# Turning the four y columns into rows on TensorE, and one store in place of four

## The chip, the cores and the metric

The kernel runs on one core of a Trainium2 chip. The metric is the device time of one execution in microseconds (us); the median of the runs stands for the kernel.

## The reference, cut to what matters

A recommendation model's tower for 512 samples. Each sample looks up one row of 128 numbers in each of 26 tables; with its dense vector these make 27 vectors, whose 351 pairwise dot products, followed by the dense vector, go through three layers:

```python
combined = jnp.concatenate([sparse_x, dense_x[:, None, :]], axis=1)     # 512 x 27 x 128
interact = jnp.einsum('bfd,bgd->bfg', combined, combined)
z = interact[:, _TRIU_I, _TRIU_J]                                       # 512 x 351
h = jnp.concatenate([z, r_dense_x], axis=1)                             # 512 x 479
h = jnp.maximum(h @ W_top1 + b_top1, 0.0)                               # 512 x 512
h = jnp.maximum(h @ W_top2 + b_top2, 0.0)                               # 512 x 256
y = h @ W_top3                                                          # 512 x 1
```

## The kernel before

The 512 samples are four tiles of 128 (`TILES = 4`), a sample to a partition. Nineteen tables are gathered row by row (GpSimd, line 356); seven small ones are multiplied with one-hot matrices on TensorE (lines 592 and 594). A list of steps, `plan()`, written by hand, fixes the order of the work, and TensorE (PE), VectorE (DVE) and ScalarE (ACT) each walk the same list and take the steps that concern them. Semaphores join them: `wait_ge(sem, n)` holds an engine until the count is n, `.then_inc(sem, 1)` raises it when the instruction is done.

For each tile the PE transposes gathered rows (line 607), makes the dot products (line 628), DVE (line 282) and ACT (line 432) move them into `pairs`, ACT (line 440) and DVE (line 508) split them into a high and a low part, and the PE does layer 1 in three matmuls a chunk (lines 568, 569 and 572) into the PSUM bank `h_bank`. ACT applies the ReLU, the PE transposes h1 ("turn"), DVE copies it back, and the PE does layer 2 into `ht_bank`. DVE then computes max(h2, 0) * w3 and its sum over the row in one instruction, which leaves one column of `y`, a 128 x 4 tile in SBUF: column t holds the result of tile t (lines 538 and 550).

The last tile is cut finer, since nothing is left to do beside it: layer 1 in two halves (`last_layer1`), two half turns (`last_turn`, lines 667 and 544), the bias of layer 2 by a matmul with a row of ones (line 683), layer 2 in two halves (line 688), and DVE's sum (line 550) straight from the bank.

The sync engine's queue (SP) first issues all loads and then the stores of y, each behind the semaphore `y_done` of its column:

```python
for t in range(TILES - 1):
    sp.wait_ge(y_done, t + 1)
    sp.dma_start(out[t * P:(t + 1) * P, :], y[:, t:t + 1]).then_inc(y_out, 16)
sp.wait_ge(y_done, TILES)
sp.dma_start(out[(TILES - 1) * P:B, :], y[:, TILES - 1:TILES]).then_inc(y_out, 16)
sp.wait_ge(y_out, 16 * TILES)
```

A column of y lies in 128 partitions, 4 bytes in each, so one store is 128 pieces of 4 bytes; in `out` they are 512 bytes in a row. The last wait holds the program until all four have landed. `ident` is a 128 x 128 identity that GpSimd makes at the start.

Of the kernel before, what the change touches and what calls it, by code (L numbers as in the profile page):

```python
# [24 lines left out]
B, D, P = 512, 128, 128  # L25
TILES = B // P
# [46 lines left out]
def plan():  # L73

    transposes = [("transpose", t, g) for t in range(TILES) for g in range(len(GROUPS))]
    steps = []

    def take(n):


        for _ in range(n):
            steps.append(transposes.pop(0))
            if steps[-1][1] < TILES - 1 and steps[-1][2] == len(GROUPS) - 2:
                steps.append(transposes.pop(0))  # L90

    def weights(c):
        return [("weights_hi", c), ("weights_lo", c)]

    def dots(t, beside):

        for m in range(SPANS):
            steps.append(("dots", t, m))
            for step in beside[m]:
                take(1) if step == "take" else steps.append(step)  # L100
        steps.append(("split", t))

    for i in range(N_HOT):
        steps.append(("hot", i))

        if i in (2, 3):
            steps.append(("x_hi" if i == 2 else "x_slot", 0))
        if i >= N_HOT - 2:
            n = (i - N_HOT + 2) * W_EARLY // 2
            steps.extend(("weights_hi", c) for c in W_ORDER[n:n + W_EARLY // 2])  # L110
        steps.append(("hot_slot", i))
        take(1 if i >= 1 else 0)
    take(1)
    steps.extend([("pads", 0), ("x_lo", 0)])
    steps.extend(("weights_lo", c) for c in W_ORDER[:W_EARLY])
    dots(0, [weights(3), ["take"] + weights(4), weights(5), []])
    take(1)
    steps.append(("layer1", 0, 0))
    steps.extend(weights(6))
    steps.append(("layer1", 0, 1))  # L120
    take(1)
    steps.extend([("layer1", 0, 2), ("layer1", 0, 3)])
    dots(1, [[("turn", 0)], [], ["take"], []])
    steps.append(("layer2", 0))
    take(1)
    steps.extend([("layer1", 1, 0), ("layer1", 1, 1)])
    take(1)
    steps.append(("layer1", 1, 2))
    take(2)
    steps.append(("layer1", 1, 3))  # L130
    dots(2, [[("turn", 1)], [], ["take"], []])
    steps.append(("layer2", 1))
    take(1)
    steps.extend([("layer1", 2, 0), ("layer1", 2, 1)])
    take(1)
    steps.append(("layer1", 2, 2))
    take(1)
    steps.append(("layer1", 2, 3))
    take(2)
    steps.append(("turn", 2))  # L140
    dots(3, [[]] * SPANS)
    return steps + [("layer2", 2), ("last_layer1", 0), ("last_layer1", 1), ("last_turn", 0), ("last_bias", 0),
                    ("last_turn", 1), ("last_layer2", 0), ("last_layer2", 1)]


def dlrm_kernel(nc, ids, hot_ids, dense_t, tables, w_pairs, w_dense, w2, b2, w3, out):
# [4 lines left out]
    with ExitStack() as ctx:  # L151
        def sb(name, shape, dt=f32):
            return ctx.enter_context(nc.sbuf_tensor(name, shape, dt))
# [4 lines left out]
        def sem(name):  # L158
            return ctx.enter_context(nc.semaphore(name))
# [31 lines left out]
        h2 = sb("h2", [P, H2])  # L191
        h2_w3 = sb("h2_w3", [P, H2])
        y = sb("y", [P, TILES])
        ident = sb("ident", [P, P])
        one = sb("one", [1, P])

# [32 lines left out]
        h1_full, h1_done, h1t_full, h1t_done = sem("h1_full"), sem("h1_done"), sem("h1t_full"), sem("h1t_done")  # L229
        h2_full, h2_done, y_done = sem("h2_full"), sem("h2_done"), sem("y_done")  # L230
        one_done = sem("one_done")

        block = ctx.enter_context(nc.Block())

# [50 lines left out]
        @block.sync  # L285
        def _(sp):
            sp.dma_start(idx[:], ids).then_inc(ids_in, 16)

            def load_hot(i):
                if i >= IDB_RING:  # L290
                    for c in (CHUNKS[i - IDB_RING] - 2, CHUNKS[i - IDB_RING] - 1):
                        hots_built(sp, i - IDB_RING, c)
                sp.dma_start(hot_ids_b[:, i % IDB_RING, :],
                             hot_ids[i:i + 1, :].partition_broadcast(ROW_PARTS).rearrange("p o b -> p (o b)")
                             ).then_inc(hot_ids_in[i % IDB_RING], 16)
                if i >= TABLE_RING:
                    sp.wait_ge(table_lo_done, tables_split(i - TABLE_RING + 1))
                n = CHUNKS[i] * D
                src = tables[ONE_HOT[i]].rearrange("(p c) d -> p (c d)", p=ROW_PARTS)

                for lo, hi in ((0, 112), (112, ROW_PARTS)):
                    sp.dma_start(table_raw[lo:hi, i % TABLE_RING, 0:n], src[lo:hi, :]  # L302
                                 ).then_inc(table_in[i % TABLE_RING], 16)

            for i in range(TABLE_RING):
                load_hot(i)
            sp.dma_start(x_t[:], dense_t).then_inc(x_in, 16)
            for i in range(TABLE_RING, N_HOT):
                load_hot(i)

            def load_weights(chunks):
                for c in chunks:
                    src = w_pairs[:, c * H1:(c + 1) * H1] if c < QCOLS else w_dense
                    sp.dma_start(w1_raw[:, W_PLACES[c], :], src).then_inc(w1_in[c], 16)

            load_weights([QCOLS])
            sp.wait_ge(table_lo_done, tables_split(N_HOT - 1))
            load_weights([0, 1])  # L320
            for i, chunks in ((N_HOT - 3, [2]), (N_HOT - 2, [3]), (N_HOT - 1, [4, 5, 6])):
                if i == N_HOT - 1:
                    sp.wait_ge(table_lo_done, tables_split(N_HOT))
                for c in (CHUNKS[i] - 2, CHUNKS[i] - 1):
                    hots_built(sp, i, c)
                load_weights(chunks)
            sp.dma_start(w2_sb[:], w2.rearrange("(c p) n -> p c n", p=P)).then_inc(w2_in, 16)
            sp.dma_start(b2_b[:], b2.partition_broadcast(P).rearrange("p o n -> p (o n)")).then_inc(b2_in, 16)
            sp.dma_start(w3_b[:], w3.partition_broadcast(P).rearrange("p o n -> p (o n)")).then_inc(w3_in, 16)

            for t in range(TILES - 1):
                sp.wait_ge(y_done, t + 1)
                sp.dma_start(out[t * P:(t + 1) * P, :], y[:, t:t + 1]).then_inc(y_out, 16)
            sp.wait_ge(y_done, TILES)
            sp.dma_start(out[(TILES - 1) * P:B, :], y[:, TILES - 1:TILES]).then_inc(y_out, 16)
            sp.wait_ge(y_out, 16 * TILES)

        @block.gpsimd
        def _(pool):
# [120 lines left out]
        def _(dve):  # L460
# [14 lines left out]
            for step in STEPS:  # L475
# [46 lines left out]
                elif kind == "turn":  # L522

                    dve.wait_ge(h1t_full, i + 1)
                    if i >= 2:
                        dve.wait_ge(h2_full, i - 1)
                    dve.tensor_copy(h1_t[:, i % 2, :], ht_bank[:]).then_inc(h1t_done, 1)
                elif kind == "layer2":

                    if i == 0:  # L530
                        dve.wait_ge(b2_in, 16)
                        dve.wait_ge(w3_in, 16)
                    dve.wait_ge(h2_full, i + 1)
                    if i >= 1:
                        dve.wait_ge(y_done, i)
                    dve.tensor_tensor(h2[:], ht_bank[:, 0:H2], b2_b[:], ALU.add).then_inc(h2_done, 1)
                    dve.wait_ge(h2_done, i + 1)
                    dve.scalar_tensor_tensor(out=h2_w3[:], in0=h2[:], scalar=0.0, in1=w3_b[:], op0=ALU.max,
                                             op1=ALU.mult, accum_out=y[:, i:i + 1]).then_inc(y_done, 1)
                elif kind == "last_turn":  # L540

                    dve.wait_ge(h1t_full, TILES + i)
                    dve.wait_ge(h2_full, TILES - 2)
                    dve.tensor_copy(h1_t[:, (TILES - 1) % 2, i * HALF:(i + 1) * HALF],
                                    ht_halves[i][:, 0:HALF]).then_inc(h1t_done, 1)
                elif kind == "last_layer2" and i == 1:

                    dve.wait_ge(h2_full, TILES)
                    dve.wait_ge(y_done, TILES - 1)
                    dve.scalar_tensor_tensor(out=h2_w3[:], in0=ht_bank[:, 0:H2], scalar=0.0, in1=w3_b[:],  # L550
                                             op0=ALU.max, op1=ALU.mult,
                                             accum_out=y[:, TILES - 1:TILES]).then_inc(y_done, 1)

        @block.tensor
        def _(pe):
# [22 lines left out]
            for step in STEPS:  # L578
# [105 lines left out]
                elif kind == "last_layer2":  # L684
# [4 lines left out]
                                         w2_sb[:, c, :], start=False, stop=(c == H1 // P - 1))  # L689
                    if i == 1:  # L690
                        last.then_inc(h2_full, 1)


def pair_row(f, g):
# [38 lines left out]
```

## Time and profile before

| | |
|---|---|
| median of 3 runs | 144.75 us (144.38 to 146.44) |
| profiled execution: span from the first to the last instruction | 139.7 us |
| its own time | not listed apart from its span; the median lies 5.05 us above the span |
| PE busy | 108.3 us (78%) |
| ACT busy | 89.3 us (64%) |
| GpSimd busy | 80.8 us (58%) |
| DVE busy | 79.6 us (57%) |
| granted TensorE clock, mean | 0.945 |

The profile is of one execution. "Busy" is the share of the span in which an engine executes; several work at once, so the shares don't add up to 100%. A chain of waits follows the work back from what ended last. Time to landing is counted from the start of a DMA's issue to the moment at which its semaphore is full.

### The profile page before, as it was taken

The numbers are of one execution on the slowest core, as the hardware profiler recorded it, in microseconds if no ns is written. First come the engines' busy times: TensorE is split into PE (matmuls) and PEld (weight loads), VectorE is DVE, ScalarE is ACT, GpSimd is POOL, SyncE is SP. The second block draws the span as 40 slices with busy tenths as digits, with TensorE's granted clock in tenths as the row PEclk, the third lists the DMA queues.
The fourth block names the chain that finished last, engine by engine and source line by source line (L and its number), as shares of the span: only waits on it lengthen the run. The fifth ranks groups of instructions, "written<-read, shape, count | busy, mean of one in ns | idle before, by whom it ended". The sixth has DMA issues, their size and how long they took to land.

```text
span 139.7 us, 1982 instructions
## 1 busy us (share of the span) xinstructions
PE 108.3 (78%) x639; PEld 91.5 (65%) x639; DVE 79.6 (57%) x226; ACT 89.3 (64%) x210; POOL 80.8 (58%) x83
## 2 busy tenths in 40 slices
PE   5709974796895989663999999799989889899400
PEld 5607654584583879543789977599868679798200
DVE  6064648959757966798207966029962168851200
ACT  4060527989949998997517997749995669921000
POOL 4787787878877897877877777777772000000000
PEclk9965899999999999999599999999999999999975
DMA  3897675766894479211112221442111000000000
GB/s 73 225 221 215 174 215 148 211 196 180 208 294 142 128 214 267 91 52 43 52 42 56 56 56 55 42 53 63 55 50 33 0 0 5 0 0 0 0 0 0
DMA packets 7262, 13.69 MB, mean 98 GB/s; under 512 B 2366, under 2 KB 3134, under 8 KB 7252
## 3 DMA queue, kind: packets, MB, share of 16 engines
q1 hardware_dynamic: 4820, 8.58, 22.4%
q0 software_dynamic: 2432, 4.99, 14.2%
q8 instruction: 5, 0.08, 0.3%
q14 instruction: 5, 0.04, 0.1%
HBM read 13.56 MB, written 0.00 MB: 97 GB/s over the span
## 4 chain that ended last, share of the span: by engine, by line
PE 39%; DMA 21%; ACT 17%; issue 8%; DVE 6%; SPq 2%; ACTq 0%; DVEq 0%
DMA arrivals<-tbl 21%; PE dot_span L628 14%; ACT pairs L432 10%; PE h_bank L568 5%; PE h_bank L572 5%; PE h_bank L569 5%; DVE pairs L282 4%; PE slot_bank L607 3%; ACT combined_t L421 3%; PE h_bank L592 1%; PE h_bank L594 1%; ACT table_hi L369 1%; PE ht_bank L688 1%; DVE table_lo L470 1%; SPq L302 1%
## 5 line engine op out<-in xcount | busy, mean ns | idle before, releaser
L356 POOL DMA_INDIRECT gathered<-tbl,idx x76 | 80.0, 1052 | 24.1 <-issue 22.9
L282 DVE COPY pairs<-dot_span 27x56 f32<-27x56 f32 (+1 forms) x128 | 31.0, 242 | 17.8 <-PE dot_span L628 15.9
L432 ACT ACTIVATE pairs<-dot_span 27x56 f32<-27x56 f32 (+1 forms) x128 | 32.7, 256 | 6.5 <-PE dot_span L628 4.8
L628 PE MATMUL dot_span<-combined_t 128*128 128x104 f32 x256 | 31.4, 276 | 3.0 <-DVE pairs L282 1.3
L628 PEld LDWEIGHTS dot_span<-combined_t 128*128 128x128 f32 x256 | 29.8, 192 | 5.0 <-DVE pairs L282 3.9
L421 ACT ACTIVATE combined_t<-slot_bank 128x512 f32<-128x512 f32 (+2 forms) x24 | 20.5, 897 | 5.0 <-PE slot_bank L607 4.8
L486 DVE TENSOR_SCALAR one_hot<-arrivals,row_numbers 125x512 fp32r<-125x512 int32 x49 | 20.2, 481 | 3.2 <-DMA arrivals<-hot_ids 3.2
L592 PE MATMUL h_bank<-one_hot,table_hi 125*128 125x512 f32 x32 | 14.5, 452 | 5.8 <-DVE table_lo L470 4.3
L470 DVE TENSOR_TENSOR table_lo<-arrivals,table_hi 125x1024 fp32r<-125x1024 f32 (+1 forms) x8 | 8.7, 1098 | 11.9 <-ACT table_hi L369 9.2
L568 PE MATMUL h_bank<-w_hi,pairs_hi 128*128 128x512 f32 (+1 forms) x28 | 11.5, 411 | 5.1 <-issue 3.7
L592 PE MATMUL ht_bank<-one_hot,table_hi 125*128 125x512 f32 x24 | 10.0, 415 | 5.8 <-ACT one_hot L386 5.5
L594 PE MATMUL h_bank<-one_hot,table_lo 125*128 125x512 f32 x32 | 13.7, 429 | 0.0
L369 ACT ACTIVATE table_hi<-arrivals 125x1024 fp32r<-125x1024 f32 (+1 forms) x8 | 7.5, 951 | 8.7 <-DMA arrivals<-tbl 8.7
L607 PE MATMUL slot_bank<-ident,gathered 128*128 128x128 f32 x76 | 11.8, 279 | 0.9 <-ACT combined_t L421 0.9
L592 PEld LDWEIGHTS h_bank<-one_hot,table_hi 125*128 125x128 f32 x32 | 6.8, 213 | 8.2 <-DVE table_lo L470 4.6
L607 PEld LDWEIGHTS slot_bank<-ident,gathered 128*128 128x128 f32 x76 | 9.6, 145 | 3.1 <-ACT combined_t L421 1.1
L572 PE MATMUL h_bank<-w_hi,pairs_lo 128*128 128x512 f32 (+1 forms) x28 | 11.0, 392 | 0.0
L569 PE MATMUL h_bank<-w_lo,pairs_hi 128*128 128x512 f32 (+1 forms) x28 | 10.8, 385 | 0.0
L568 PEld LDWEIGHTS h_bank<-w_hi,pairs_hi 128*128 128x128 f32 x28 | 5.6, 201 | 7.1 <-issue 5.8
L592 PEld LDWEIGHTS ht_bank<-one_hot,table_hi 125*128 125x128 f32 x24 | 4.5, 188 | 8.2 <-ACT one_hot L386 6.8
L594 PE MATMUL ht_bank<-one_hot,table_lo 125*128 125x512 f32 x24 | 9.4, 391 | 0.0
L508 DVE TENSOR_TENSOR pairs_lo<-pairs,pairs_hi 128x128 fp32r<-128x128 f32 (+2 forms) x12 | 5.6, 470 | 3.7 <-ACT pairs_hi L440 3.3
(70 smaller groups left out, 117.2 us busy)
## 6 DMA issues: line engine op xcount, KB each, us to landing
arrivals<-tbl SPq DMA_DIRECT2D x7, 448.0 KB
arrivals<-w_pairs SPq DMA_DIRECT2D x7, 256.0 KB, 4.7
arrivals<-hot_ids SPq DMA_DIRECT2D x7, 250.0 KB
gathered<-tbl,idx POOLq DMA_INDIRECT x76, 3.6
w_sb<-w SPq DMA_DIRECT2D x1, 512.0 KB, 5.8
arrivals<-tbl SPq DMA_DIRECT2D x7, 52.0 KB
x_t<-dense_t SPq DMA_DIRECT2D x1, 256.0 KB, 11.3
arrivals<-w_dense SPq DMA_DIRECT2D x1, 256.0 KB, 7.8
```

What stands on the lines that cost most here:

```text
L282: last = copy(dst, src)
L356: pool.indirect_dma_start(gathered[:, t % GATHER_RING, n, :], None, tables[GATHERED[n]], bass.IndirectOffsetOnAxis(ap=idx[:, at:at + 1], a ...
L421: act.activation(combined_t[:, i, :, :, lo:hi].rearrange("p k j g -> p g j k"), slot_banks[n % 2][:, 0:g * P].rearrange("p (g j k) -> p g ...
L432: move_dots(lambda d, a: act.activation(d, a, ACT.Copy), i, m, (2, 3)).then_inc(moved_act, 1)
L486: dve.tensor_scalar(one_hot[:, n % HOT_RING, :], hot_ids_b[:, i % IDB_RING, :], row_numbers[CHUNKS[i]][:, c:c + 1], None, ALU.is_equal).th ...
L568: pe.matmul(to, hi, w1_hi[:, c, lo_col:hi_col], start=(n == 0), stop=False)
L569: pe.matmul(to, hi, w1_lo[:, c, lo_col:hi_col], start=False, stop=False)
L572: last = pe.matmul(to, lo, w1_hi[:, c, lo_col:hi_col], start=False, stop=(n == len(parts) - 1))
L592: pe.matmul(bank[:], table_hi[:, r, c * D:(c + 1) * D], one_hot[:, m % HOT_RING, :], start=(c == 0), stop=False)
L594: last = pe.matmul(bank[:], table_lo[:, r, c * D:(c + 1) * D], one_hot[:, m % HOT_RING, :], start=False, stop=(c == CHUNKS[i] - 1))
L607: last = pe.transpose(bank[:, m * P:(m + 1) * P], gathered[:, i % GATHER_RING, lo + m, :], ident[:])
L628: last = pe.matmul(dot_spans[n % 2][:, at:at + QUADS * COLS], combined_t[:, i, k].rearrange("p j s -> p (j s)"), combined_t[:, i, k, :, 1: ...
```

## The change

The four stores of SP go. A step `y_rows` is appended to the plan. In it the PE waits for all four columns of y (`y_done`) and for the last ReLU's read of `h_bank` (`h1_done`), and multiplies y by the identity, which puts column t of y into partition t of `h_bank`, 128 numbers in a row. DVE copies the four rows into a new SBUF tile `y_rows` (4 x 128), and SP stores that tile by one DMA. A row of y_rows is 512 bytes and goes to 512 contiguous bytes of `out`: four pieces.

```diff
@@ plan()
-                    ("last_turn", 1), ("last_layer2", 0), ("last_layer2", 1)]
+                    ("last_turn", 1), ("last_layer2", 0), ("last_layer2", 1), ("y_rows", 0)]
@@ dlrm_kernel(...)
         y = sb("y", [P, TILES])
+        y_rows = sb("y_rows", [TILES, P])
...
+        y_turned, y_rows_done = sem("y_turned"), sem("y_rows_done")
@@ SP
-            for t in range(TILES - 1):
-                sp.wait_ge(y_done, t + 1)
-                sp.dma_start(out[t * P:(t + 1) * P, :], y[:, t:t + 1]).then_inc(y_out, 16)
-            sp.wait_ge(y_done, TILES)
-            sp.dma_start(out[(TILES - 1) * P:B, :], y[:, TILES - 1:TILES]).then_inc(y_out, 16)
-            sp.wait_ge(y_out, 16 * TILES)
+            sp.wait_ge(y_rows_done, 1)
+            sp.dma_start(out.rearrange("(t p) o -> t (p o)", p=P), y_rows[:]).then_inc(y_out, 16)
+            sp.wait_ge(y_out, 16)
@@ DVE
+                elif kind == "y_rows":
+
+                    dve.wait_ge(y_turned, 1)
+                    dve.tensor_copy(y_rows[:], h_bank[0:TILES, 0:P]).then_inc(y_rows_done, 1)
@@ PE
+                elif kind == "y_rows":
+
+                    pe.wait_ge(y_done, TILES)
+                    pe.wait_ge(h1_done, TILES + 1)
+                    pe.matmul(h_bank[0:TILES, 0:P], y[:], ident[:], start=True, stop=True).then_inc(y_turned, 1)
```

The end of SP's queue in the kernel before (a row is the line, the operation, the tile written and read, and partitions x elements of the SBUF side):

```order
L327 DMA w_sb<-w 128x4x256
L328 DMA b_b<-b 128x256
L329 DMA w_b<-w 128x256
L333 DMA out<-y 128x1 x3
L335 DMA out<-y 128x1
```

The same end in the changed kernel, whose line numbers are one or two higher there:

```order
L329 DMA w_sb<-w 128x4x256
L330 DMA b_b<-b 128x256
L331 DMA w_b<-w 128x256
L334 DMA out<-y_rows 4x128
L151 UNCONDITIONAL_BRANCH
```

The four stores have become one, of four rows, and it is the last instruction of the queue. The end of the PE's program in the changed kernel:

```order
L670 MATMUL slot_bank<-ident,h 128x128 x2
L686 MATMUL ht_bank<-b_b,one 128x256
L670 MATMUL dot_span<-ident,h 128x128 x2
L691 MATMUL ht_bank<-w_sb,h_t 128x256 x4
L699 MATMUL h_bank<-ident,y 4x128
```

Only the last row is new; what stands ahead of it is in the order of before.

## Rows read from the trace of the kernel before

**Rows 1.** Chain of waits, in order of time: start us, us, what.

```profile
121.59 0.32 ACT pairs_hi L440
121.95 0.39 PE h_bank L568
...
128.05 0.63 PE ht_bank L683 x2
128.68 0.37 PE dot_span L667 x2
129.04 1.74 PE ht_bank L688 x8
130.79 0.02 issue
130.81 0.42 DVE h_w L550
131.23 0.01 DVEq L151
```

**Rows 2.** Timeline of the last microseconds: start us, us, instruction, [idle before].

```profile
128.88 1.89 PE L688 MATMUL ht_bank<-w_sb,h_t 128*128 128x256 f32 x8
...
130.81 0.42 DVE L550 SCALAR_TENSOR_TENSOR h_w<-ht_bank,w_b 128x256 f32<-128x256 f32 x1 [1.30 <-PE ht_bank L688]
131.16 0.08 DVE L550 DVE_READ_ACCUMULATOR h_w<-ht_bank,w_b 128x1 f32 x1
131.27 0.33 SPq L335 DMA_DIRECT2D out<-y  x1
```

**Rows 3.** Waits of SyncE's queue: us in total, times, longest us.

```profile
SPq L333 <- DVE h_w L538: 72.3, 3, 35.1
...
SPq L151 <- DMA out<-y: 7.7, 1, 7.7
SPq L335 <- DVE h_w L550: 6.5, 1, 6.5
```

**Rows 4.** The closing instructions: duration ns, first and last start us.

```profile
L151 SPq COMPARE_BRANCH  x1: 33/33/33, 139.3 to 139.3; - x1
...
L151 SPq EVENT_SEMAPHORE  x1: 17/17/17, 139.6 to 139.6; - x1
...
L151 DVEq EVENT_SEMAPHORE  x1: 21/21/21, 139.7 to 139.7; - x1
```

**Rows 5.** Stretches after the last issue: length, busy, then PEclk, DMA share, GB/s.

```profile
131.60:132.00 0.40, 0.00 (x0) 0.00 (x0) 0.00 (x0) 0.00 (x0) 0.00 (x0) 1.00 0.00 0
132.00:132.40 0.40, 0.00 (x0) 0.00 (x0) 0.00 (x0) 0.00 (x0) 0.00 (x0) 1.00 0.19 1
132.40:132.80 0.40, 0.00 (x0) 0.00 (x0) 0.00 (x0) 0.00 (x0) 0.00 (x0) 1.00 0.00 0
132.80:133.20 0.40, 0.00 (x0) 0.00 (x0) 0.00 (x0) 0.00 (x0) 0.00 (x0) 1.00 0.00 0
133.20:133.60 0.40, 0.00 (x0) 0.00 (x0) 0.00 (x0) 0.00 (x0) 0.00 (x0) 1.00 0.00 0
133.60:134.00 0.40, 0.00 (x0) 0.00 (x0) 0.00 (x0) 0.00 (x0) 0.00 (x0) 1.00 0.00 0
134.00:136.00 2.00, 0.00 (x0) 0.00 (x0) 0.00 (x0) 0.00 (x0) 0.00 (x0) 0.62 0.00 0
136.00:139.70 3.70, 0.00 (x0) 0.00 (x0) 0.00 (x0) 0.00 (x0) 0.00 (x0) 0.50 0.00 0
```

**Rows 6.** The stores of y: issue ns, starts; landing of all four; of the last.

```profile
L333 SPq DMA_DIRECT2D out<-y x3: 333/344/348, 86.5 to 124.4; - x3
...
DMA to landing us min/median/max: 6.7/7.2/8.0
...
105.83 0.34 SPq L333 DMA_DIRECT2D out<-y  x1
...
DMA to landing us min/median/max: 8.0/8.0/8.0
```

**Rows 7.** Waits of all engines, 84 to 119 us, the longest and GpSimd's.

```profile
DVE pairs L282 <- PE dot_span L628: 8.5, 3, 6.9
POOL gathered L356 <- issue: 5.2, 17, 0.3
```

**Rows 8.** Timeline of the last turn and the bias matmul.

```profile
127.98 0.29 PEld L683 LDWEIGHTS ht_bank<-b_b,one 1*128 1x128 f32 x2 [0.17 <-issue]
127.98 0.70 PE L683 MATMUL ht_bank<-b_b,one 1*128 1x256 f32 x2
...
128.60 0.20 PEld L667 LDWEIGHTS dot_span<-ident,h 128*128 128x128 f32 x2 [0.33 <-ACT h L456]
128.61 0.44 PE L667 MATMUL dot_span<-ident,h 128*128 128x128 f32 x2
...
129.08 0.42 DVE L544 COPY h_t<-dot_span 128x256 f32<-128x256 f32 x1 [0.57 <-PE dot_span L667]
```

**Rows 9.** DVE copies out of PSUM by shape, 119 to 140 us: busy, mean ns.

```profile
L282 DVE COPY pairs<-dot_span 27x56 f32<-27x56 f32 x7 | 1.7, 247 | 0.1
...
L544 DVE COPY h_t<-dot_span 128x256 f32<-128x256 f32 x1 | 0.4, 425 | 0.6 <-PE dot_span L667 0.6
```

**Rows 10.** DMA issues: count, KB each, median us to landing.

```profile
gathered<-tbl,idx POOLq DMA_INDIRECT x76, 3.6
...
idx<-ids SPq DMA_DIRECT2D x1, 52.0 KB, 1.8
```

## The prediction, made before the changed kernel ran

> **What bounds the kernel now.** I read the chain of waits from its last piece backwards, then the instructions of the last microseconds, then what SyncE waits for at the very end, since a change of the last store can matter only there. The chain closes with layer 2 of the last tile on TensorE (the PE) and the sum over w3 on VectorE (DVE) [rows 1]. The reader should see that this chain stops at 131.2 us, while the span is 139.7 us: the last 8.5 us hold no computing at all. The timeline gives the hand-over. The last DVE operation starts at 130.81, its read of the accumulator ends at 131.24, and SyncE issues the last store at 131.27 [rows 2]. After that only one wait is left, SyncE's for that store, 7.7 us long [rows 3]. From issue to landing the store takes 8.0 us, so it lands at 131.27 + 8.0 = 139.27; the closing branch and semaphores start at 139.3 and the last are at 139.7, which is 0.4 us more [rows 4]. Each microsecond between 131.24 and 139.3 is a microsecond of the whole. All else that this change touches earlier than 131.24 has to be shown to matter before it counts.
>
> **Where the 8 us go.** The store moves 128 pieces of 4 bytes. By stretches of time the DMA engines are busy 19% of 132.0 to 132.4 and of no other slice up to 139.7 [rows 5]: the pieces have left about 1 us after the issue, and almost 7 us pass in which no engine moves anything, though the store hasn't landed. So the price isn't bytes, nor the issue (333 ns), but the time until writes that have been sent count as landed. All four stores of y cost this: 6.7 us at least, 7.2 the median, 8.0 the last [rows 6]. They are the program's only writes to memory off the core, so no row shows a store of another shape, and what the new store takes is the one large unknown.
>
> **What the change removes.** (a) The last store's 8.0 us. (b) The three earlier stores, issued at 86.5, 105.8 and 124.4. SyncE has nothing else to do then; its waits for them (72.3 us in all) are for DVE's y, and nothing is queued behind them but the next store [rows 3, 6]. What they could have disturbed is the row gathers, as long as these run. Between 84 and 119 us no engine's wait of the listing is for a DMA; the longest are DVE's for the dot products and GpSimd's are issue time of 0.3 each [rows 7]. I cost (b) at nothing: PE, DVE and ScalarE work hides it.
>
> **What it adds, all of it behind y's last column, in series.**
> 1. The PE has been idle since layer 2 and stands at its wait for y. Where a semaphore releases it elsewhere, it starts 0.04 us after (ScalarE's 0.32 us piece of the chain from 121.59 ends at 121.91, the PE begins at 121.95) [rows 1]. The second new wait, for the last h1, was met long before. 0.04 us. Nothing is queued behind either on the PE.
> 2. One matmul: y (128x4) as the stationary side, the identity (128 columns) streamed, into h_bank[0:4, 0:128]. The plain fp32 matmuls of this kernel are recorded twice (4 matmuls of layer 2 as x8, the one bias matmul as x2), the transposes once [rows 2, 8]. So I expect two records of 128 columns. The nearest rows: two transposes of 128 columns each take from the weight load at 128.60 until DVE starts to copy them at 129.08, 0.48 us; the bias matmul, two records of 256 columns, takes from 127.98 to 128.68, 0.70 us, with other work at its end [rows 8]. Our two records have the columns of the first. Taken 0.48, with 0.3 and 0.7 as the ends. The granted clock is 1.00, the 2.4 GHz level, up to 134 [rows 5], so the pause before it doesn't slow it.
> 3. DVE copies 4x128 from PSUM. What sets the price is the length of the row: 56 elements take 247 ns, 256 take 425 [rows 9], which is 0.89 ns an element; at 128 this gives 247 + 72 x 0.89 = 311 ns. Taken 0.30, ends 0.25 and 0.42.
> 4. SyncE's reaction and issue are there before as well (0.03 and 0.33 us) and count in neither sum.
> Sum 0.04 + 0.48 + 0.30 = 0.82, ends 0.6 and 1.2. Nothing hides it.
>
> **What the new store takes.** It has 4 pieces of 512 bytes. From above: the stores of 128 pieces of 4 bytes took 6.7 to 8.0 [rows 6]. From below: the load of `ids`, 128 pieces of 416 bytes and 52 KB, landed in 1.8 us from its issue on an idle chip. Between them the gathers, 128 pieces of 512 bytes each, landed in 3.6 us as a median, through GpSimd's queue and among other traffic [rows 10]. I take 2.0, near the lowest row. Reason: about 0.9 us of any of it lies between issue and packets (131.27 to a little over 132 [rows 5]); what is left, some 7 us, is waited for by 128 writes that all fall in the same 512 bytes. If they are finished one after another, a piece costs 7 / 128 = 0.055 us, four cost 0.2; if each of 16 engines finishes its own eight in turn, a piece costs 7 / 8 = 0.9. The sums are 0.9 + 0.2 = 1.1 and 0.9 + 0.9 = 1.8, and the shortest landing that the trace shows is 1.8 too. Its range is 1.8 to 3.6.
>
> A rule speaks against this. The Trainium skill, "DMA: Bandwidth & Descriptors", section "Anatomy of one DMA — SWDGE (gpsimd) path", puts a DMA at a fixed 2.0 us or so plus bytes over bandwidth, most of it the wait for the write receipt, and constant. The trace disagrees for the store before: 8.0 us for 512 bytes. By that rule the number of pieces would be free, and the change would pay its 0.8 us for nothing. Read for the new store alone, the rule would put it at 2.0 us, an estimate from that page that comes to the same total as mine. The same page (section "Why a DMA increments its semaphore by 16 and not by 1") says that a DMA whose slowest dimension has four rows runs on at most four engines; no row here shows that, and for 2 KB I let it change nothing.
>
> **The sum.** 139.7 - 8.0 + 2.0 + 0.8 = 134.5 us for the span. The profiled execution's own time isn't listed apart from its span; the median of the runs, 144.75, lies 5.05 above the span, which I keep as what lies around it. 134.5 + 5.05 = 139.55; predicted 139.5, 3.6% below the median. The runs of before spread from 144.38 to 146.44.
>
> **Rivals.**
> - *A store pays a fixed wait.* If the 7 us behind the packets are the price of any write off the core and don't depend on its pieces, the landing stays at 7.2 to 8.0 and TensorE's and DVE's 0.8 (at most 1.2) come on top: 144.75 + 0.8 = 145.6, up to 146.0. This is the slower end; it decides from a landing of 8.0 - 0.8 = 7.2 us upwards. For it: all four stores cost about the same, with and without gathers around them. Against it: they are all of one shape, and the loads with a wait of the same kind land in 1.8 [rows 10]. Chance 7%.
> - *Half-way.* Pieces matter, but a write has a long wait of its own, or four 512-byte pieces on few engines take as long as a gather or longer: landing 3.6 to 6, time 144.75 - 8.0 + 3.6 + 0.8 = 141.1, up to 143.5. For it: the 3.6 of the gathers [rows 10], and no write in the trace below 6.7. Against: the gathers go through another queue with 32 times the pieces. Chance 15%.
> - *The store isn't four pieces.* If the program cut it into 4-byte elements after all, the landing would stay and the time be 145.6 again. The order of SyncE's queue shows one store of 4x128 from y_rows, with rows contiguous on both sides; 1%.
> - *The early stores had cost something.* Then their absence brings up to a few tenths more, 139.2. Nothing in [rows 7] speaks for it; 3%, inside the range.
>
> **How the numbers follow.** Forecast, landing 1.8 to 3.6 us: 74%, from 144.75 - 8.0 + 1.8 + 0.6 = 139.15 to 144.75 - 8.0 + 3.6 + 1.2 = 141.55. The runs of a kernel differ by tenths (144.38 against 144.75), and the last store of the median run may have landed in the 7.2 of the other stores instead of 8.0, which makes the gain 0.8 smaller. So the range is 138.7 to 141.9; it leaves out the upper part of the half-way case and the fixed wait, some 15% together. About 2% is what a measurement of this kernel can tell from no change: that is 141.85 and 147.6. Faster by over 2%: forecast, the early stores and half of half-way, 85%. Within 2%: the rest of half-way and the fixed wait, 13%. Slower by over 2%: it needs a fixed wait and over 2 us in the tail besides, 2%.
>
> **What the changed profile would show.** The last store issued at 132.1 (131.27 + 0.82), its landing near 2 us and no other store; two PE records on h_bank from y of together 0.4 to 0.5 us; a DVE copy of 0.3; SyncE's last wait under 2 us instead of 7.7; everything up to 131.2 as before. The prediction is wrong if the new store lands in over 3.6 us, if the PE takes over 1 us to turn four columns, or if the chain of waits before 131.2 moves.

## The result, and the profile after

| | before | changed |
|---|---|---|
| median | 144.56 us (143.51 to 146.44, 4 runs) | 137.61 us (137.04 to 141.22, 4 runs) |
| ratio to before, 95% interval | | 0.9577 (0.9517 to 0.9636) |
| the same two kernels, another chip | 144.92 us (11 runs) | 136.99 us (6 runs), ratio 0.9476 (0.9423 to 0.9529) |
| profiled span | 139.7 us | 135.2 us |

The change makes the kernel 4 to 5% faster. The forecast was 139.5 us, with 138.7 as its lowest; the gain is larger than that. Some executions of either kernel fall into a slower state: medians and ranges are given over all runs, while ratios, and differences in us between two kernels, leave those executions out.

The end of the changed kernel, its timeline (start us, us, instruction, [idle before]):

```profile
132.45 0.42 DVE L549 SCALAR_TENSOR_TENSOR h_w<-ht_bank,w_b 128x256 f32<-128x256 f32 x1 [1.30 <-PE ht_bank L691]
132.80 0.08 DVE L549 DVE_READ_ACCUMULATOR h_w<-ht_bank,w_b 128x1 f32 x1
132.94 0.09 PEld L699 LDWEIGHTS h_bank<-ident,y 128*4 128x4 f32 x2 [0.93 <-DVE h_w L549]
132.94 0.38 PE L699 MATMUL h_bank<-ident,y 128*4 128x128 f32 x2 [0.53 <-DVE h_w L549]
133.36 0.28 DVE L555 COPY y_rows<-h_bank 4x128 f32<-4x128 f32 x1 [0.47 <-PE h_bank L699]
133.66 0.29 SPq L334 DMA_DIRECT2D out<-y_rows  x1
```

It answers to [rows 2]. From the end of the accumulator's read (132.80 + 0.08 = 132.88) to the issue of the store (133.66) pass 0.78 us; in the kernel before that hand-over took 0.03, so 0.75 is new. SyncE's wait that answers to the 7.7 us of [rows 3], and its closing branch, which answers to [rows 4]:

```profile
SPq L151 <- DMA out<-y_rows: 0.9, 1, 0.9
```

```profile
L151 SPq COMPARE_BRANCH  x1: 33/33/33, 134.9 to 134.9; - x1
```

The store issued at 133.66 is waited for until 134.9: 1.2 us, where the old one took 8.0. From the last sum's end to the end of the span it is 135.2 - 132.88 = 2.3 us, before 139.7 - 131.24 = 8.5. So the tail gave 6.15 us. The profiled span fell by 4.5 only, as the last sum comes 1.65 us later than in the profiled execution of before (132.88 against 131.24). This part of the program was expected to stay as it was. DVE's sums of tiles 0, 1 and 2 show where the difference arises, before:

```profile
86.02 0.43 DVE L538 SCALAR_TENSOR_TENSOR h_w<-h,w_b 128x256 f32<-128x256 f32 x1
105.37 0.42 DVE L538 SCALAR_TENSOR_TENSOR h_w<-h,w_b 128x256 f32<-128x256 f32 x1
123.94 0.42 DVE L538 SCALAR_TENSOR_TENSOR h_w<-h,w_b 128x256 f32<-128x256 f32 x1
```

and in the changed kernel:

```profile
87.60 0.43 DVE L537 SCALAR_TENSOR_TENSOR h_w<-h,w_b 128x256 f32<-128x256 f32 x1
106.97 0.42 DVE L537 SCALAR_TENSOR_TENSOR h_w<-h,w_b 128x256 f32<-128x256 f32 x1
125.56 0.42 DVE L537 SCALAR_TENSOR_TENSOR h_w<-h,w_b 128x256 f32<-128x256 f32 x1
```

The first sum is 1.6 us later already, ahead of any store of y; from there the two keep step (19.4 and 18.6 us from sum to sum). In the traces of all runs together the first sum comes anywhere from 85.6 to 90.0, with and without early stores. So this shift varies from execution to execution and isn't the change's doing; what makes it vary stays open.

Left to explain are the time around the span and the size of the gain. The changed kernel's four runs list time and span each (137.04 and 135.2, 137.29 and 135.5, 141.22 and 139.4, 137.93 and 136.1): always 1.8 us apart, not 5.05. And the gain in time is some 7 us, where the tail gave 6.15.

### The profile page after: what moved, and what is told of

It is laid out like the page before. It is cut to its first block, busy times and chain, and to the rows that moved or that the text cites. A ratio compares the mean times of both kernels' runs of the same rounds, so it can differ in the third digit from the quotient of the medians.

```text
span 135.2 us, 1985 instructions
## 1 busy us (share of the span) xinstructions
PE 109.7 (81%) x641; PEld 92.4 (68%) x641; DVE 79.8 (59%) x227; ACT 89.4 (66%) x210; POOL 83.6 (62%) x83
## 4 chain that ended last, share of the span: by engine, by line
PE 48%; ACT 19%; DMA 14%; issue 9%; DVE 6%; SPq 2%; ACTq 0%
PE dot_span L631 15%; DMA arrivals<-tbl 14%; ACT pairs L431 10%; PE h_bank L571 5%; PE h_bank L575 5%; PE h_bank L572 5%; PE slot_bank L610 4%; DVE pairs L284 4%; ACT combined_t L420 4%; PE ht_bank L595 3%; PE ht_bank L597 3%; PE h_bank L595 2%; PE h_bank L597 2%; ACT one_hot L385 1%; DVE one_hot L485 1%
## 5 line engine op out<-in xcount | busy, mean ns | idle before, releaser
L355 POOL DMA_INDIRECT gathered<-tbl,idx x76 | 82.9, 1090 | 24.1 <-issue 22.2
L380 ACT ACTIVATE distance<-arrivals,last_rows 125x512 f32<-125x512 int32 x7 | 4.9, 695 | 4.9 <-DMA arrivals<-hot_ids 4.9
```

Source lines behind the costliest of these rows:

```text
L355: pool.indirect_dma_start(gathered[:, t % GATHER_RING, n, :], None, tables[GATHERED[n]], bass.IndirectOffsetOnAxis(ap=idx[:, at:at + 1], a ...
```

## The experiments

In all of them "before" is run beside, and ratios are to it.

**1. The kernel before, with its spans listed.**

> The kernel before, unchanged, so that each of its timed runs has its span beside it. The changed kernel's four runs all lie 1.8 us above their spans, while the median before lay 5.05 us above the one span that was known. Theory A: the 4-byte stores leave something that lasts beyond the last instruction; every run then lies 3.5 to 5 us above its own span. Rival B: what lies around the span is 1.8 us for both kernels, and the profiled execution of before was only shorter than its timed runs; each run then lies 1.8 us above its span, and spans are 142 to 143 us.

The profiled execution took 151.47 us with a span of 149.7: 1.8 us apart. That is so in every run whose span is listed, so A falls; B holds in its 1.8, though not in its spans, which were 142.4 to 149.7. By the same 1.8 us the execution that the prediction read (span 139.7) took 141.5, worked out, which is 2 to 5 us shorter than every timed run of before (143.51 to 146.44). It wasn't a typical one. On the chip of this experiment before spread from 144.21 to 152.06. In the profiled execution TensorE waited once for gathered rows:

```profile
PE slot_bank L607 <- DMA gathered<-tbl,idx: 5.8, 1, 5.8
```

No such wait was in the trace of before. One execution proves nothing alone, but it pointed to the early stores.

**2. Early stores kept, only the last column turned.**

Against the changed kernel:

```diff
+            for t in range(TILES - 1):
+                sp.wait_ge(y_done, t + 1)
+                sp.dma_start(out[t * P:(t + 1) * P, :], y[:, t:t + 1]).then_inc(y_out, 16)
             sp.wait_ge(y_rows_done, 1)
-            sp.dma_start(out.rearrange("(t p) o -> t (p o)", p=P), y_rows[:]).then_inc(y_out, 16)
+            sp.dma_start(out[(TILES - 1) * P:B, :].rearrange("p o -> o p"), y_rows[0:1, :]).then_inc(y_out, 16)
...
```

The matmul and the copy of the turn are cut to the one column in the same way, and the last wait is for all four stores.

> Columns 0 to 2 are stored early as before, 128 pieces of 4 bytes each; only the last column is turned and stored as one piece of 512 bytes. If only the last store counts (as predicted), the time is that of the changed kernel, about 137.6 us, and the last landing 1.2 us. If the early stores cost up to 3 us, in the work before 131 us or after the end, the time is 139 to 141 us.

140.11 us, ratio 0.961 (0.942 to 0.979): too wide to tell. Then on one chip, beside the changed kernel:

> The changed kernel, unchanged, beside the next two on one chip. If run to run the time ahead of the last store varies by some us, its spans spread over 2 us or more while the tail from the last sum's end to the end of the span stays at 2.3 us. Median about 137.6 us.

> Early stores of columns 0 to 2 as before, only the last column turned. If the early stores cost nothing, the same as the changed kernel within 0.5 us; if they cost the 1.9 us that the prediction lacks, 1.9 us more.

The changed kernel 136.99 us, ratio 0.9476 (0.9423 to 0.9529); with early stores 138.95 us, ratio 0.9557 (0.9484 to 0.9630). The difference is 1.6 us (138.16 against 136.57) and 0.8% by ratios, with intervals that overlap: in the direction of a cost, not settled.

**3. No early stores, the last one as before.** Columns 0 to 2 of the output are left out. Against the kernel before:

```diff
-            for t in range(TILES - 1):
-                sp.wait_ge(y_done, t + 1)
-                sp.dma_start(out[t * P:(t + 1) * P, :], y[:, t:t + 1]).then_inc(y_out, 16)
...
-            sp.wait_ge(y_out, 16 * TILES)
+            sp.wait_ge(y_out, 16)
```

> Columns 0 to 2 of the result are not stored at all (left out); the last is stored as before, 128 pieces of 4 bytes. If the early stores cost nothing, the time is that of before, 144.6 us. If they cost the 1.9 us that the prediction lacks, it is 142.7 us.

> Columns 0 to 2 not stored (left out), the last as 128 pieces of 4 bytes. If early stores cost nothing, the same as before within 0.5 us, and 6 us above the changed kernel; if they cost 1.9 us, 1.9 us below before.

143.6 us with ratio 0.982 (0.967 to 0.996), and again 142.7 us with ratio 0.9797 (0.9717 to 0.9878). Both intervals lie below 1, and all six runs of the second (140.74 to 143.63) lie below the lowest of the eleven of before beside them (143.84). In the kernel before, three stores whose landing holds up nothing in the program until its very end cost about 2%: 144.44 - 142.13 = 2.3 us. What remains to the changed kernel on that chip, 142.13 - 136.57 = 5.6 us, is the last store; the traces gave 6.15 for it.

**4. What the early stores do.** Two kernels equal but for the place that the pieces go to. To the changed kernel are added three stores of 128 pieces of 4 bytes, when columns 0 to 2 are ready, into scratch memory: 512 bytes from piece to piece in one, side by side in the other.

```diff
+            for t in range(TILES - 1):
+                sp.wait_ge(y_done, t + 1)
+                sp.dma_start(y_apart[t], y[:, t:t + 1], allow_slow_non_contiguous=True).then_inc(y_early, 16)
```

> The changed kernel with three more stores of 128 4-byte pieces, issued when columns 0, 1 and 2 are ready, into scratch memory with every piece 512 bytes from the next. If early stores disturb the gathers only when their pieces pile up in one place, the gathers between 85 and 95 us land in 2.5 us as in the changed kernel, and the time is the changed kernel's, about 0.95 of before. If any 128 small pieces disturb them, it is as e11.

> The same three early stores, with the pieces side by side in 512 bytes of scratch, as the kernel before has them. The gathers between 85 and 95 us land in 4.7 to 5.7 us, in part of the executions the PE waits 4 to 6 us for the last gathers, and the median is 1 to 3 us above e10.

Apart: 138.45 us, ratio 0.9487 (0.9376 to 0.9598). Side by side: 139.15 us, ratio 0.9637 (0.9542 to 0.9731). The ratios differ by 1.5%, in the direction that was expected; the intervals overlap, so the time alone doesn't settle it. What the stores do to the gathers is read from the traces. DMA issues from 85 to 95 us, in which the first early store falls (count, KB each, median us to landing), side by side:

```profile
gathered<-tbl,idx POOLq DMA_INDIRECT x8, 5.3
y_near<-y SPq DMA_DIRECT2D x1, 0.5 KB, 7.7
```

Apart:

```profile
gathered<-tbl,idx POOLq DMA_INDIRECT x8, 2.5
```

The changed kernel, without early stores:

```profile
gathered<-tbl,idx POOLq DMA_INDIRECT x9, 2.5
```

And the kernel before:

```profile
gathered<-tbl,idx POOLq DMA_INDIRECT x9, 4.7
out<-y SPq DMA_DIRECT2D x1, 0.5 KB, 7.3
```

A gather that meets such a store lands in about 5 us instead of 2.5 (medians of those whose landing the profile lists; beside the store with its pieces apart a single one took 3.4). The traces of experiment 3, which are the kernel before without the early stores, have 2.5 and 2.6 there. In this stretch the gathers have slack: from the first sum to the second it is 19.4 us in every trace. The second early store comes about 19 us after the first, when the last rows of tile 3 are fetched, and these have little. Side by side, TensorE's and GpSimd's and SyncE's timelines around it (one fence each):

```profile
112.23 0.64 PE L616 MATMUL slot_bank<-ident,gathered 128*128 128x128 f32 x3 [3.17 <-DMA gathered<-tbl,idx]
```

```profile
105.61 0.94 POOL L361 DMA_INDIRECT gathered<-tbl,idx  x1 [0.30 <-issue]
106.86 0.94 POOL L361 DMA_INDIRECT gathered<-tbl,idx  x1 [0.31 <-issue]
```

```profile
105.45 0.33 SPq L337 DMA_DIRECT2D y_near<-y  x1
```

Two gathers are issued just behind the store; they landed in 6.5 and 5.4 us, and TensorE waits 3.2 us for rows (4 to 6 were expected). In the profiled execution of before GpSimd's last gather was issued first:

```profile
104.25 1.44 POOL L356 DMA_INDIRECT gathered<-tbl,idx  x1 [0.30 <-issue]
```

Its issue ended at 105.69, 0.14 us ahead of the second store of y (105.83) [rows 6], and no gather was left to come behind the store. In experiment 1 the last gathers were issued at 106.6 and 107.9, the store at 107.1; those gathers landed in 9.8 and 8.7 us. In the second trace of experiment 2 (store at 106.1, last gather at 106.3) it was 7.7 us and a wait of 4.2. So the cost is a matter of which of two queues comes first, which varies from run to run.

What it costs can be read from DVE's sums of tiles 1 and 2, in experiment 1:

```profile
106.58 0.49 DVE L538 SCALAR_TENSOR_TENSOR h_w<-h,w_b 128x256 f32<-128x256 f32 x1
132.89 0.43 DVE L538 SCALAR_TENSOR_TENSOR h_w<-h,w_b 128x256 f32<-128x256 f32 x1
```

They are 26.3 us apart, where before and the changed kernel have 18.6. Of the five traces with early stores side by side, the three in which a gather was issued behind the second store have 26.3, 24.4 and 22.8; the two others (before, and the first of experiment 2) and all nine traces of the remaining kernels have 18.6, with no wait of TensorE for gathered rows over 0.3. One of the nine, the second row of stores in experiment 5, is nearly in step with the kernel with its pieces side by side (second sum at 105.4 against 105.0, last gathers at 106.0 and 107.3 against 105.6 and 106.9) and stores nothing early: its last gathers landed in 2.4 to 2.7 us, where the other's took 6.5 and 5.4. The loss is more than the wait: 7.7, 5.8 and 4.2 us for waits of 5.8, 4.2 and 3.2. TensorE's granted clock fell meanwhile, which fits: in experiment 1 the engine stood from 110.7 to 116.5, and from about 115 to 121 the clock was 0.50, the 1.2 GHz level. One thing stays open: in the execution with the pieces apart the second early store was issued at 109.21, after the last gather (106.38), so no trace shows such a store meet the last gathers.

**5. What makes such a store slow.** First one store of all of y straight from its columns, 512 pieces, against the kernel before:

```diff
...
             sp.wait_ge(y_done, TILES)
-            sp.dma_start(out[(TILES - 1) * P:B, :], y[:, TILES - 1:TILES]).then_inc(y_out, 16)
+            sp.dma_start(out.rearrange("(t p) o -> p (t o)", p=P), y[:], allow_slow_non_contiguous=True).then_inc(y_out, 16)
```

> No turn: one store at the end straight from y, 512 pieces of 4 bytes. If a landing is paid by the piece one after another (7 us for 128, 0.055 each), it takes 28 us or so and the time is about 165 us; if each of 16 engines finishes its own pieces in turn, the landing is the same 28 us. If the cost is a fixed wait for a write, it stays at 7 to 8 us and the time is that of before, 144.6.

145.66 us, with a landing of 9.6 us. Both expectations fail: with four times the pieces the landing is 1.6 us longer than before's 8.0, neither the same nor 20 us longer. So a row of twelve stores behind the changed kernel's own, each waited for before the next is issued, all from one tile (the start of a row less that of the row before is the earlier store's landing and 0.03 us or so of reaction).

> The changed kernel with twelve more stores behind its own, into scratch memory, each waited for before the next; only the landing of each counts, not the time of the kernel. Theory C, places that share a stretch: 128 pieces of 4 bytes into one 512-byte stretch land in 7 to 8 us, the same 128 pieces into stretches of their own, 512 bytes apart, in under 2.5. Rival D, the small piece itself (each engine finishes its eight pieces one after another, about 0.9 us each): both take 7 to 8 us, and 16 pieces of 4 bytes, one for each engine, take about 2 us in either place. By D 128 pieces of 512 bytes land in 2 us or so if only pieces under 512 bytes are slow, and 128 pieces of 64 and 256 bytes in 7 to 8 us. Rival E, any first small store: the first of the series is slow and its repetition at the end is not.

```diff
+            sp.dma_start(one_row, h2_w3[:, 0:1]).then_inc(tried[0], 16)
+            sp.wait_ge(tried[0], 16)
+            sp.dma_start(y_wide[:, 0:1], h2_w3[:, 0:1], allow_slow_non_contiguous=True).then_inc(tried[1], 16)
+            sp.wait_ge(tried[1], 16)
...
```

SyncE's timeline. In order: the kernel's own store; 128 pieces of 4 bytes side by side; the same 512 bytes apart; 128 of 512 bytes; 128 of 64 bytes, 512 apart; 16 of 32 bytes side by side; 16 of 4 side by side; 127 of 4 side by side; 16 of 4 apart; one of 4; 128 of 256; the second store again; 4 of 512.

```profile
134.79 0.29 SPq L337 DMA_DIRECT2D out<-y_rows  x1
135.99 0.33 SPq L341 DMA_DIRECT2D y_copy<-h_w  x1
143.27 0.32 SPq L343 DMA_DIRECT2D y_wide<-h_w  x1
144.67 0.32 SPq L345 DMA_DIRECT2D y_wide<-h_w  x1
146.20 0.32 SPq L347 DMA_DIRECT2D y_wide<-h_w  x1
147.61 0.32 SPq L349 DMA_DIRECT2D y_copy<-h_w  x1
148.95 0.32 SPq L351 DMA_DIRECT2D y_copy<-h_w  x1
150.27 0.22 SPq L353 DMA_DIRECT2D y_copy<-h_w  x1
159.83 0.30 SPq L355 DMA_DIRECT2D y_wide<-h_w  x1
161.12 0.22 SPq L357 DMA_DIRECT2D y_wide<-h_w  x1
162.15 0.34 SPq L359 DMA_DIRECT2D y_wide<-h_w  x1
163.61 0.34 SPq L361 DMA_DIRECT2D y_copy<-h_w  x1
170.98 0.26 SPq L363 DMA_DIRECT2D y_wide<-h_w  x1
```

This is one execution. Slow are only many pieces side by side: 143.27 - 135.99 = 7.3 us, 7.4 when repeated at the end, 9.6 for 127 (which weren't tried apart). The same 128 pieces of 4 bytes in places of their own take 1.4, and 64 KB in 512-byte pieces 1.5. C holds. D and E fall: 128 small pieces as such cost nothing, and the first isn't special. How far apart they must be:

> The changed kernel with another twelve stores behind its own into scratch memory, each waited for; only the landings count. In place of 128 pieces of 4 bytes side by side (7.3 us) and 512 bytes apart (1.4): 32, 64 and 112 pieces side by side; 128 pieces of 4 bytes at 8, 16, 32, 64, 128 and 256 bytes from start to start; 128 pieces of 8, 32 and 64 bytes side by side. If pieces wait for each other inside one stretch of some 32 to 64 bytes, the landing falls to under 2 us at that distance and pieces of that size are fast side by side. If the number of pieces in flight into a small area is what counts, it falls steadily with distance and rises with the count, from 1.3 at 16 towards 7.3 at 128.

In order: the kernel's own store; 32, 64 and 112 pieces of 4 bytes side by side; 128 pieces of 4 bytes with starts 8, 16, 32, 64, 128 and 256 bytes apart; 128 pieces of 8, 32 and 64 bytes side by side.

```profile
132.05 0.29 SPq L337 DMA_DIRECT2D out<-y_rows  x1
133.25 0.32 SPq L341 DMA_DIRECT2D y_copy<-h_w  x1
136.29 0.49 SPq L343 DMA_DIRECT2D y_copy<-h_w  x1
145.06 0.31 SPq L345 DMA_DIRECT2D y_copy<-h_w  x1
152.72 0.34 SPq L347 DMA_DIRECT2D y_many<-h_w  x1
156.55 0.34 SPq L349 DMA_DIRECT2D y_many<-h_w  x1
159.47 0.32 SPq L351 DMA_DIRECT2D y_many<-h_w  x1
160.88 0.32 SPq L353 DMA_DIRECT2D y_many<-h_w  x1
162.28 0.32 SPq L355 DMA_DIRECT2D y_many<-h_w  x1
163.69 0.32 SPq L357 DMA_DIRECT2D y_many<-h_w  x1
165.09 0.32 SPq L359 DMA_DIRECT2D y_many<-h_w  x1
167.91 0.32 SPq L361 DMA_DIRECT2D y_many<-h_w  x1
169.31 0.32 SPq L363 DMA_DIRECT2D y_many<-h_w  x1
```

With starts 8 bytes apart it is 3.8 us, 16 apart 2.9, from 32 on 1.4. Side by side, pieces of 8 bytes take 2.8, of 32 bytes 1.4. What is slow is several pieces within one 32-byte stretch, and many of them. The count isn't a steady line: 16 pieces 1.3, 32 pieces 3.0, 64 pieces 8.8, 112 pieces 7.7. The 16 lay eight to a stretch and took no longer than 16 apart, so sharing a stretch isn't enough by itself; why the count matters as it does stays open. Each distance and count stands in one execution. The Trainium skill, "DMA: Bandwidth & Descriptors", section "How a descriptor splits into AXI transactions", gives 32 bytes as one beat of the path, the same size; that this is the cause no run shows. Its section "Specifications" says that transfers below 512 bytes are read, modified and written; the runs show no wait for 4-byte pieces in places of their own, 1.4 us against 1.5 for whole 512-byte ones.

**6. A cheaper turn.** Pieces of 64 and 256 bytes landed fast, so pieces of 128 should too. These DVE alone can make, by a turn of y in 32x32 blocks after each column, and each column is then stored as four pieces. Against the kernel before:

```diff
-            for t in range(TILES - 1):
-                sp.wait_ge(y_done, t + 1)
-                sp.dma_start(out[t * P:(t + 1) * P, :], y[:, t:t + 1]).then_inc(y_out, 16)
-            sp.wait_ge(y_done, TILES)
-            sp.dma_start(out[(TILES - 1) * P:B, :], y[:, TILES - 1:TILES]).then_inc(y_out, 16)
+            for t in range(TILES):
+                sp.wait_ge(y_turned, t + 1)
+                sp.dma_start(out[t * P:(t + 1) * P, :].rearrange("(g k) o -> g (k o)", g=QUADS),
+                             y_t[t:P:QUAD, t, :]).then_inc(y_out, 16)
...
+                    dve.wait_ge(y_done, i + 1)
+                    dve.transpose(y_t[:, i, :], y[:]).then_inc(y_turned, 1)
```

> No PE matmul and no copy: DVE turns 32x32 blocks of y after each column, and each column is stored as four pieces of 128 bytes, the first three early. If pieces of 128 bytes don't pile up, the last landing is 1.2 to 1.3 us, the tail from the last sum to the end loses some 0.5 us against the changed kernel (0.78 us of turn and copy become 0.15 to 0.3), and the gathers land in 2.5 us. Time 0.3 to 0.5 us below e10.

136.86 us, ratio 0.9527 (0.9468 to 0.9586). It can't be told from the changed kernel (0.9476 and 0.9577, on other chips), nor is it below the kernel with the three stores apart, as was expected (0.9487).

```profile
135.17 0.21 DVE L563 STREAM_TRANSPOSE y_t<-y 128x32 f32<-128x32 f32 x1
135.41 0.50 SPq L335 DMA_DIRECT2D out<-y_t  x1
```

The turn takes 0.21 us in place of 0.38 and 0.28, but the issue 0.50 in place of 0.29, and SyncE waits for the store until 137.0, 1.6 us from its issue in place of 1.2. The last sum ends at 135.13, so the tail is 137.3 - 135.13 = 2.2 us against 2.3. The expected 0.5 us shrinks to 0.1. The gathers from 85 to 95 us land in 2.5, as expected.

## Why the prediction missed

- *What bounds the end.* Right. The last store's wait was the end of the program, and its removal is the larger part of the gain.
- *What it adds, 0.82 us.* Right: 0.75 measured. The wake-up took 0.06 (132.88 to 132.94, expected 0.04), the matmul until DVE starts 0.42 (expected 0.48), the copy 0.28 (expected 0.30).
- *What the new store takes, 2.0 us from 1.8 to 3.6.* The mechanism was right, the size off, and below the lower end: 1.2 us. The lower bound was a load of 52 KB, the shortest landing that the trace showed; nothing there excluded less, and it should have been left open downwards. Worth 0.8 us of the miss of 1.9 (139.5 - 137.6). Of the two pictures of pieces that wait their turn neither price, 0.055 nor 0.9 us a piece, is what the counts show, and pieces apart don't wait at all. The rule of 2.0 us that the prediction takes from the Trainium skill, "DMA: Bandwidth & Descriptors", section "Anatomy of one DMA — SWDGE (gpsimd) path", is stated there for DMAs that GpSimd issues; this one is SyncE's, and took 1.2.
- *What the change removes, (b), three early stores at nothing.* Wrong, and the largest part: by difference 1.1 us of the miss. They cost about 2% (experiment 3). The step argued from waits between 84 and 119 us [rows 7], in an execution that was lucky: GpSimd's last gather had left 0.14 us before the store. The warning stood in the trace: gathers landed in 4.7 us around the first store, against 2.5 from 50 to 84 us. The prediction used only their median over the whole program [rows 10]. The rival of the early stores had 3% and a few tenths of a us.
- *The sum's frame.* Wrong too. 5.05 us were carried along as lying around the span. It is 1.8; the other 3 us were the distance between a lucky execution and the median. Part of that is what the change could remove, the stall of experiment 4; part isn't: the first sum came at 86.0 in that execution, at 87.2 in the other trace of before, and at 87.6 and 89.2 in the two of the changed kernel. The sum hid both in a constant.
- *The rivals.* A fixed wait (145.6 us) and the half-way case (141.1 to 143.5) fell: the new store landed in 1.2 us, and 4-byte pieces apart land in 1.4.
- *The sign "if the chain of waits before 131.2 moves".* It moved, by 1.65 us, but before any store of y, so it says nothing of the change.

The terms where both were measured on one chip: early stores 2.3 us, last store 5.6, together 7.9 (144.44 - 136.57). In the first result the gain was 7.1 (144.38 - 137.29). How much the early stores cost in a given run depends on the two queues; that this makes the difference between the chips isn't shown.

## What to carry to other kernels

A column of results stored as 4-byte pieces next to each other can be slow to land and slow other transfers beside it; turn it into rows first, or write pieces of 32 bytes or more, as far as these runs show, and look at landing times of the other queues around such a store, not only at who waits. Before a sum is made from one profiled execution, compare its span plus the usual distance with the timed runs: a gap there can be a stall that this execution happened to miss. A time taken from the smallest transfer in the trace is no lower bound for a smaller one: the load of 52 KB took 1.8 us, the store of 2 KB 1.2.

## What the runs showed of the hardware

- Stores to memory off the core whose pieces don't share a 32-byte stretch landed in 1.0 to 1.6 us after the start of their issue, from 4 bytes to 64 KB.
- 128 pieces of 4 bytes side by side took 6.5 to 8.1 us; 64 side by side took 8.8 us, 16 took 1.3.
- While such a store was on its way, gathers of another queue landed in about 5 us as a median instead of 2.5, and those issued right behind the second store in 5.4 to 9.8.
- After TensorE had waited 3.2 to 5.8 us, the time lost was 1.0 to 1.9 us more than the wait; its granted clock was 0.50, the 1.2 GHz level, for 2 to 6 us.
